# A selective-scan kernel: softplus as one ScalarE function, residual sums as accumulating transfers, stages placed anew

**Profile.** How to read it: one execution, slowest core, us unless ns; L and a number is a source line. 1 busy time by engine, 2 the same in 40 slices (tenths; PEclk the granted TensorE clock), 3 DMA queues, 4 the chain that set the end, 5 groups by cost and what they waited for, 6 DMA issues and landing times. The chain is left out here.

```text
span 1011.0 us, 9248 instructions
## 1 busy us (share of the span) xinstructions
PE 849.2 (84%) x2387; PEld 396.8 (39%) x2387; DVE 916.7 (91%) x984; ACT 752.5 (74%) x1252; POOL 888.6 (88%) x423
## 2 busy tenths in 40 slices
PE   6587788889989898998989898998989899787673
PEld 3233333344444444344434434443434444333242
DVE  4689999999999999999999999999999999999931
ACT  4775867777978878787877878797787878674646
POOL 0379899999999999999999999999999999999731
PEclk9889999999999999999999999999999999989887
DMA  2534444444443545444454544535353545445200
GB/s 68 180 129 147 162 159 162 145 147 158 153 162 124 190 150 164 143 160 148 149 182 140 171 144 140 175 136 179 125 180 126 162 141 159 146 142 173 70 11 31
DMA packets 55894, 144.91 MB, mean 143 GB/s; under 512 B 5114, under 2 KB 22562, under 8 KB 55842
## 3 DMA queue, kind: packets, MB, share of 16 engines
q1 hardware_dynamic: 54466, 144.30, 43.4%
q10 hardware_dynamic: 1376, 0.03, 0.1%
HBM read 139.08 MB, written 5.24 MB: 143 GB/s over the span
## 5 line engine op out<-in xcount | busy, mean ns | idle before, releaser
L311 POOL TENSOR_TENSOR prod<-h,bc 128x1024 f32<-128x1024 f32 x256 | 601.8, 2368 | 50.3 <-DVE h L709 50.2
L709 DVE TENSOR_TENSOR_SCAN h<-da,dbu 128x512 f32<-128x512 f32 x512 | 597.6, 1208 | 28.1 <-ACT da L554 28.1
L762 PE MATMUL y_acc<-prod,ident 128*128 128x512 f32 x1024 | 498.8, 620 | 36.2 <-POOL prod L311 36.1
L554 ACT ACTIVATE da<-dt,neg_a 128x512 f32<-128x512 f32 x512 | 350.2, 686 | 216.1 <-DVE h L709 214.7
L762 PEld LDWEIGHTS y_acc<-prod,ident 128*128 128x128 f32 x1024 | 195.8, 200 | 275.7 <-issue 194.0
L637 DVE TENSOR_TENSOR dbu<-dtu_ps,bc 128x1024 f32<-128x1024 f32 x205 | 246.4, 1202 | 2.2 <-issue 2.2
L820 PE MATMUL misc<-hT,tap_wT 128*128 128x512 f32 (+3 forms) x256 | 124.2, 603 | 3.8 <-ACT hT L376 3.3
L317 POOL TENSOR_TENSOR dbu<-dtu,bc 128x1024 f32<-128x1024 f32 x47 | 112.5, 2393 | 0.0
L820 PEld LDWEIGHTS misc<-hT,tap_wT 128*128 128x128 f32 x256 | 47.9, 192 | 69.8 <-issue 54.3
L303 POOL TENSOR_TENSOR shift<-neg_mean,r 128x16 f32<-128x16 f32 x22 | 5.8, 262 | 57.4 <-ACT r L397 57.4
L758 PE MATMUL y_acc<-xz,diag_d 128*128 128x512 f32 x64 | 32.4, 630 | 23.5 <-DVE yg L648 23.5
(11 more groups left out here) (102 smaller groups left out, 864.9 us busy)
## 6 DMA issues: line engine op xcount, KB each, us to landing
bc<-bc_scratch SPq DMA_DIRECT2D x128, 1024.0 KB, 5.4
xr<-in_L_attn_x SPq DMA_DIRECT2D x16, 256.0 KB, 3.3
out<-o SPq DMA_DIRECT2D x16, 256.0 KB, 5.1
bc_scratch<-low SPq DMA_DIRECT2D x16, 64.0 KB, 5.0
h<-in_L_attn_in_proj_w SPq DMA_DIRECT2D x1, 256.0 KB, 3.7
h<-in_L_attn_out_proj_w SPq DMA_DIRECT2D x1, 128.0 KB
h<-in_L_ffn_W_r SPq DMA_DIRECT2D x1, 64.0 KB
h<-in_L_ffn_W_k SPq DMA_DIRECT2D x1, 64.0 KB
```

Source lines behind the costliest of these rows:

```text
L311: nc.gpsimd.tensor_tensor(prod[:, t % PROD_RING], h[:, t % H_RING], c_row(t), ALU.mult).then_inc(prod_made, 1)
L554: nc.scalar.activation(da[:, half], dt[:, u % 2, half], ACT.Exp, scale=neg_a[:, half, s:s + 1]).then_inc(da_made, 1)
L709: nc.vector.tensor_tensor_scan(h[:, t % H_RING, half], da[:, half], dbu[:, t % DBU_RING, half], 0.0, ALU.mult, ALU.add).then_inc(scanned, 1)
L762: last = nc.tensor.matmul(y_acc[:, half], ident[:], prod[:, t % PROD_RING, half], start=False, stop=(s == S - 1))
```

**Timings so far.**

- median of 3 runs: 1012.65 us
- profiled execution, its own time: 1012.78 us
- its span: 1011.0 us
- PE busy: 849.2 us (84%)
- DVE busy: 916.7 us (91%)
- ACT busy: 752.5 us (74%)
- POOL busy: 888.6 us (88%)
- DMA: 144.91 MB, 143 GB/s on average

**Reference program.**

```python
h = ln(x) * gamma + beta       # of an outer ln(x)
xin, z = split(h @ in_proj_w.T)                 # 256 inner channels each
xc = silu(causal_conv(xin, conv_w, conv_b))     # 4 taps
dt, B, C = split(xc @ x_proj_w.T)               # 8, 16, 16
dt = softplus(dt @ dt_proj_w.T + dt_proj_b)     # 256 channels
# 16 states: h[l] = exp(dt*A) * h[l-1] + dt*xc*B[l];  y = sum over states of h*C
y = (scan(xc, dt, A, B, C) + xc * D) * silu(z)
x1 = x + ln(ln(x) + y @ out_proj_w.T)
r = sigmoid(mix_r(ln(x1)) @ W_r.T);  k = relu(mix_k(ln(x1)) @ W_k.T) ** 2
out = x1 + ln(ln(x1) + r * (k @ W_v.T))   # as the reference nests it
```

**Modification.** Softplus becomes one ScalarE function per half with its own function table, loaded before it and followed by a reload of the exp and ln table; the three GpSimd sums of it go. The residual sums of batches 0 to 13 become transfers that accumulate, issued from GpSimd's queue; those of batches 14 and 15 stay GpSimd additions. `POOL_STATES` grows from 3 to 5 states of 16, and the stages get new places.

```diff
-POOL_STATES = (0, 4, 7)
+POOL_STATES = (0, 3, 6, 8, 12)
...
-    "x_load": (-64, 0), "bc_store": (-13, 0), "out_store": (66, 0),
-
-    "soft_gap": (-10, 0), "soft_sum": (-9, 0), "dt_sum": (-6, 0), "dtu": (-5, 0), "x1_add": (30, 0), "out_add": (65, 0),
-
-    "hn": (-26, 0), "ht": (-24, 0), "conv_out0": (-21, 0), "conv_out1": (-19, 0), "z_out0": (-18, 0),
-    "z_out1": (-17, 0), "silu": (-16, 1), "low": (-14, 0), "dt_out0": (-13, 0), "dt_out1": (-12, 0),
-    "soft_exp": (-12, 1), "soft_ln": (-11, 0), "soft_lin": (-11, 1), "soft_relu": (-7, 1), "dtu_copy": (-2, 1),
-    "x1_scale": (28, 1), "f_scale": (43, 1), "ft": (45, 1), "key_out": (47, 0), "key_sq": (47, 1),
-    "tanh": (48, 1), "o_scale": (62, 1),
-
-    "bn_front": (-48, 2), "gate_y": (18, 2), "take_v": (21, 0), "bn_attn": (22, 0), "bn_mid": (33, 0),
-    "take_o": (50, 0), "bn_out": (51, 0),
-
-    "xproj": (-15, 1), "value": (49, 0), "dt0": (-14, 1), "dt1": (-13, 0), "outproj": (20, 0), "front_tr": (-25, 0),
-    "conv0": (-23, 0), "conv1": (-21, 0), "back_tr": (44, 1), "key": (46, 0), "z0": (-19, 1), "z1": (-18, 1),
-    "gate": (47, 1),
+    "x_load": (-64, 0), "bc_store": (-11, 0), "out_store": (72, 0),
+
+    "dtu": (-6, 0), "x1_add": (29, 0), "out_add": (71, 0),
+
+    "hn": (-26, 0), "ht": (-22, 0), "conv_out0": (-19, 0), "conv_out1": (-17, 0), "z_out0": (-16, 0),
+    "z_out1": (-15, 0), "silu": (-14, 1), "low": (-12, 0), "soft": (-9, 0), "dtu_copy": (-2, 1),
+    "x1_scale": (27, 0), "f_scale": (44, 1), "ft": (47, 1), "key_out": (49, 0), "key_sq": (49, 1),
+    "tanh": (50, 1), "o_scale": (69, 0),
+
+    "bn_front": (-46, 1), "bn_mid": (34, 1), "gate_y": (18, 2), "take_o": (52, 0), "bn_out": (52, 2),
+    "take_v": (21, 2), "bn_attn": (23, 1),
+
+    "value": (51, 0), "xproj": (-13, 1), "outproj": (20, 0), "dt0": (-11, 0), "dt1": (-10, 0), "front_tr": (-23, 0),
+    "conv0": (-21, 0), "conv1": (-19, 0), "back_tr": (46, 1), "key": (48, 0), "z0": (-17, 1), "z1": (-16, 1),
+    "gate": (49, 1),
 }
 
-POINT_AT = {"log_var": (-41, 0), "rstd": (-41, 1), "shift": (-41, 0)}
+POINT_AT = {"log_var": (-39, 0), "rstd": (-39, 1), "shift": (-39, 0)}
 
 MOVED = {
-    ("hn", 1): (-22, 0), ("front_tr", 1): (-17, 0), ("ht", 1): (-16, 0), ("conv0", 1): (-12, 0), ("conv1", 1): (-10, 0),
+    ("front_tr", 0): (-25, 0), ("ht", 0): (-24, 0), ("conv0", 0): (-23, 0), ("conv1", 0): (-21, 0),
+    ("conv_out0", 0): (-21, 0), ("conv_out1", 0): (-19, 0), ("z0", 0): (-19, 1), ("z1", 0): (-18, 1),
+    ("xproj", 0): (-15, 1), ("low", 0): (-14, 0), ("bc_store", 0): (-13, 0), ("dt0", 0): (-14, 1), ("dt1", 0): (-13, 0),
+    ("soft", 0): (-12, 1), ("bn_front", 0): (-48, 2), ("dtu_copy", 0): (1, 0),
+    ("bn_front", 1): (-32, 2), ("log_var", 1): (-23, 0), ("rstd", 1): (-23, 1), ("hn", 1): (-22, 0),
+    ("front_tr", 1): (-17, 0), ("ht", 1): (-16, 0), ("conv0", 1): (-12, 0), ("conv1", 1): (-10, 0),
     ("z0", 1): (-8, 1), ("z1", 1): (-7, 1), ("conv_out0", 1): (-10, 0), ("conv_out1", 1): (0, 1), ("z_out0", 1): (1, 0),
     ("z_out1", 1): (1, 0), ("silu", 1): (1, 1), ("xproj", 1): (2, 1), ("low", 1): (3, 0), ("bc_store", 1): (4, 0),
-    ("dt0", 1): (3, 1), ("dt1", 1): (4, 0), ("dt_out0", 1): (4, 0), ("dt_out1", 1): (5, 0), ("soft_exp", 1): (5, 1),
-    ("soft_ln", 1): (6, 0), ("soft_lin", 1): (6, 1), ("soft_gap", 1): (7, 0), ("soft_sum", 1): (8, 0),
-    ("soft_relu", 1): (10, 1), ("dt_sum", 1): (11, 0), ("dtu", 1): (12, 0), ("dtu_copy", 0): (1, 0),
-    ("log_var", 1): (-23, 0), ("rstd", 1): (-23, 1),
+    ("dt0", 1): (3, 1), ("dt1", 1): (4, 0), ("soft", 1): (5, 0),
 }
-FIRST_SILU, FIRST_SOFTPLUS = (-19, 1), -5
+FIRST_SILU, FIRST_DTU = (-19, 1), -5
 FRONT_WEIGHTS, REST_WEIGHTS, TURN_REST, FIRST_Z_OUT = -46, -30, -24, -18
...
 def pool_makes_at(t):
-    return [made for made in (t + POOL_AHEAD, t + POOL_AHEAD - 1)
-            if 0 <= made < STEPS and by_pool(made) and (made == S) == (made != t + POOL_AHEAD)]
+    made = t + POOL_AHEAD
+    return [made] if 0 <= made < STEPS and by_pool(made) else []
...
+        def sum_ready(engine, sems, u):
+            if u >= 0:
+                engine.wait_ge(*((sems[2], u - BY_ADD + 1) if u >= BY_ADD else (sems[u % 2], 16 * (u // 2 + 1))))
...
+        def dt_ready(engine, u):
+            for half in range(HALVES):
+                engine.wait_ge(drained[bank_of(f"dt{half}", u)], count_of(f"dt{half}", u))
...
                 u = unit_at("out_store", t)
                 if u is not None:
-                    sp.wait_ge(out_made, u + 1)
+                    sum_ready(sp, out_made, u)
...
-                u = unit_at("soft_gap", t)
-                if u is not None and u > 0:
-                    pool.wait_ge(lw_made, 3 * u)
-                    nc.gpsimd.tensor_tensor(soft_l[:], soft_w[:], soft_l[:], ALU.subtract).then_inc(gap_made, 1)
-                u = unit_at("soft_sum", t)
-                if u is not None and u > 0:
-                    pool.wait_ge(e_made, u + 1)
-                    for half in range(HALVES):
-                        pool.wait_ge(drained[bank_of(f"dt{half}", u)], count_of(f"dt{half}", u))
-                    nc.gpsimd.tensor_tensor(dt[:, u % 2], dt[:, u % 2], soft_e[:], ALU.add).then_inc(sum_made, 1)
-                u = unit_at("dt_sum", t)
-                if u is not None and u > 0:
-                    pool.wait_ge(gap_cut, u)
-                    pool.wait_ge(sum_made, u)
-                    nc.gpsimd.tensor_tensor(dt[:, u % 2], dt[:, u % 2], soft_l[:], ALU.subtract).then_inc(dt_made, 1)
                 u = unit_at("dtu", t)
                 if u is not None and u > 0:
-                    pool.wait_ge(dt_made, u + 1)
+                    dt_ready(pool, u)
                     pool.wait_ge(silu_made, u + 1)
                     wait(pool, dtu_copied, u)
+                    wait(pool, dbu_pool, pool_made(S * u - 1))
                     nc.gpsimd.tensor_tensor(dtu[:], dt[:, u % 2], xz[:, u % XZ_RING, 0],
                                             ALU.mult).then_inc(dtu_made, 1)
                 u = unit_at("x1_add", t)
                 if u is not None:
                     pool.wait_ge(x1_scaled, u + 1)
                     x_ready(pool, u)
-                    nc.gpsimd.tensor_tensor(x1[:, u % X1_RING], x1[:, u % X1_RING], xr[:, u % X_RING],
-                                            ALU.add).then_inc(x1_made, 1)
+                    if u < BY_ADD:
+                        nc.gpsimd.dma_start(x1[:, u % X1_RING], xr[:, u % X_RING],
+                                            accum_op=ALU.add).then_inc(x1_made[u % 2], 16)
+                    else:
+                        nc.gpsimd.tensor_tensor(x1[:, u % X1_RING], x1[:, u % X1_RING], xr[:, u % X_RING],
+                                                ALU.add).then_inc(x1_made[2], 1)
                 u = unit_at("out_add", t)
                 if u is not None:
                     pool.wait_ge(o_scaled, u + 1)
-                    nc.gpsimd.tensor_tensor(o[:, u % 2], o[:, u % 2], x1[:, u % X1_RING],
-                                            ALU.add).then_inc(out_made, 1)
+                    sum_ready(pool, x1_made, u)
+                    if u < BY_ADD:
+                        nc.gpsimd.dma_start(o[:, u % 2], x1[:, u % X1_RING],
+                                            accum_op=ALU.add).then_inc(out_made[u % 2], 16)
+                    else:
+                        nc.gpsimd.tensor_tensor(o[:, u % 2], o[:, u % 2], x1[:, u % X1_RING],
+                                                ALU.add).then_inc(out_made[2], 1)
...
-                for half in range(HALVES):
-                    u = unit_at(f"dt_out{half}", t, slot)
-                    if u is not None:
-                        b = bank_of(f"dt{half}", u)
-                        act.wait_ge(filled[b], count_of(f"dt{half}", u))
-                        wait(act, dt_made, u)
-                        nc.scalar.activation(soft_e[:, half], misc[b][:], ACT.Abs,
-                                             bias=dt_bias[:, half:half + 1]).then_inc(abs_made, 1)
-                        nc.scalar.activation(dt[:, u % 2, half], misc[b][:], ACT.Relu,
-                                             bias=dt_bias[:, half:half + 1]).then_inc(drained[b], 1)
-                u = unit_at("soft_exp", t, slot)
-                if u is not None:
-                    act.wait_ge(abs_made, 2 * u + 2)
-                    nc.scalar.activation(soft_e[:], soft_e[:], ACT.Exp, scale=-1.0).then_inc(e_made, 1)
-                u = unit_at("soft_ln", t, slot)
-                if u is not None:
-                    act.wait_ge(e_made, u + 1)
-                    if u == 0:
-                        nc.scalar.activation(soft_l[:], soft_e[:], ACT.Ln, bias=one_col[:]).then_inc(first_ln, 1)
-                    else:
-                        act.wait_ge(dt_made, u)
-                        nc.scalar.activation(soft_w[:], soft_e[:], ACT.Identity, bias=one_col[:]).then_inc(lw_made, 1)
```

(66 more changed lines are left out.)

**Outcome.** Slower: a run takes 2.9% more time than it did.

The changed kernel takes 1041.83 us (median), the kernel before 1012.81 us beside it: a ratio of 1.0288, 95% interval 1.0264 to 1.0311. It is slower by 29 us. The spans of the two profiled executions, 1038.3 and 1011.0 us, differ by 27.3 us.

What follows compares the result with a forecast made beforehand. VectorE and GpSimd were taken to bound the steady steps together. 1013 us less 38, less 5, plus 18 and 2, gave about 990, or 985 with part of the block hidden; range 965 to 1006 us in 8 of 10 cases.

Steps and rivals of the forecast that it cites:

- the sum of what is given back: ScalarE's softplus block and the scan waits behind it: 3.9 us of loads and functions, 15 to 20 us of waiting.
- the softplus block: ScalarE, between a step's two exponentials: VectorE's second scan waits 1 to 1.5 us in each of 15 units, 15 to 20 us.
- ScalarE has room on average: ScalarE over the steady steps: claimed to have room as a whole; no size in us given.
- hidden behind the norm statistics: Softplus step on ScalarE: part of the block hides behind norm statistics placed there, taking the time from about 990 to 985 us.
- 38 us less on VectorE: VectorE in the steady steps: 32 of its products at 1.2 us go to GpSimd, 38 us saved.
- about 30 us net: GpSimd: 66 us less before issuing 28 accumulating transfers; at about 1.29 us each, 30 us net remains.
- 5 us less at the start: First unit: its softplus loses several serial operations before the first scan, about 5 us saved.
- For the tail 2 us more: End of the kernel: the later places of the last stages may cost 2 us.
- The rival that was named: GpSimd held about 5 us by each of 28 accumulating transfers, 140 us against 66 saved: near 1060 us; slower 0.07.
- this price: ScalarE's softplus block: two table loads at 1.28 us each.

**Why the prediction was wrong.**

The prediction was 985 us, faster; the measured time was 1041.83 us against 1012.81 us before.

- **Main cause: where one stage on TensorE was placed.** `xproj`, the product `xc @ x_proj_w.T`, moved behind the first accumulations of the next unit, which wait until VectorE has read the last unit's sum. ScalarE, which copies the result of `xproj` into `low` between two halves of `da`, the factors that VectorE's scans need, then waited 49.5 us in 14 units, where before it had waited 0.0. `da` has one buffer per half, so VectorE's scans stood with it, 1.4 to 5.2 us in each of these units. With `xproj` alone put one step earlier the kernel took 998.49 us, 43 us less than the changed kernel and 14 us less than the one before. That is more than the whole loss.

- **The step that failed** was the sum of what is given back. It held only the softplus block and took every other moved stage at nothing, since ScalarE has room on average. Two more waits of the same kind came with the new table. One is the wait at `low`, above. The other is at `x1_scale`, ScalarE's normalizing pass that makes `x1`, now two steps behind GpSimd's `shift` that it needs instead of five: ScalarE waited 32.6 us there, where before it had waited 0.0, and VectorE about 1.77 us in each of 15 units, 27 us. With the statistics that lead to `shift` one step earlier the kernel took 1023.56 us, 18 us less. An average of busy time says nothing on this: ScalarE was busy 40.3 of 56 us while VectorE waited for it.

- **The block itself** was taken at 15 to 20 us, with some 5 us of it hidden behind the norm statistics. The mechanism was right: VectorE's second scan stood 1.33 us in each of 15 units, 20 us, so the 5 us were not hidden. Its whole effect was larger: with Relu in place of the softplus and no table loads around it the kernel took 1013.57 us, 28 us less, in part since ScalarE's wait at `low` got shorter too (42.8 us). That alone also undoes the loss of 29 us; but 18 us of it stood in the prediction's sum, and the wait behind `xproj` did not.

- **What the change removes was sized rightly.** Expected were 38 us less on VectorE; its `dbu` products fell from 252.8 us (246.4 and 6.4) to 212.1 us (208.5 and 3.6). For GpSimd about 30 us net were expected, with the transfers at the price of an addition; its busy time, the issue of the transfers included, fell by 41.2 us. All of VectorE's saving went into waiting: its idle time for `da` rose by 64.6 us (28.1 to 92.7). With `xproj` and the statistics both one step earlier the kernel took 992.61 us, within the range that had been given: about 20 us less than before, where 28 were forecast.

- **Start and end.** Expected were 5 us less at the start, since the first unit's softplus is shorter. The first `yg` (VectorE's closing product of a unit) came 6.1 us earlier, but the number fits by luck: the first scan started only 1.8 us earlier (38.87 instead of 40.62 us), and the rest was won in the first unit's steps. For the tail 2 us more were expected, and it was 5.3 us. With `xproj` one step earlier it stayed as long (952.07 to 996.8 us, 44.7 us); which of the later places does this was not tried.

- **The rival that was named**, GpSimd held 5 us by each transfer, did not happen. The issue took 0.86 us, and without any transfer the kernel took 1043.07 us, no less than with them.

- **Table loads.** The Trainium skill's page "ScalarE activation tables: per-element evaluation and per-set limits" (section "What a function is on this engine") puts one load of 1283 ns between functions of different sets; the trace agrees, 1283 ns in the mean for all of the loads. The prediction had this price from the trace of the kernel before.

**What to carry to other kernels.**

When a table of places is redone, go through every stage that sits between two links of the recurrence on an in-order engine, and ask of each: what does the engine that feeds it do just ahead of it, and what does *that* wait for? A stage that moves by two steps, as `xproj` did here, can cross such a barrier, and then a saving of 40 us on the busiest engine ends in a kernel that is 29 us slower. Read busy shares for what can be saved, but read the order for what will be.

**What the runs showed of the hardware that was not expected.**

- An accumulating transfer of 256 KB within SBUF, issued from GpSimd's queue, took GpSimd 0.86 us to issue but landed only 7.3 to 7.4 us (median) after issue, beside the loads of `bc` (1 MB, 5.6 us). The Trainium skill, "DMA: Bandwidth & Descriptors", section "Anatomy of one DMA — SWDGE (gpsimd) path", fits 2.0 us plus bytes over 436 GB/s, by which an estimate for 256 KB is 2.6 us. The measured 7.3 us decide for this kernel; how much of the rest is contention was not tried.
- After a transfer of `x1` the next GpSimd products seem slower: the five behind the one at 572.10 us are recorded with 2.62 to 2.64 us each, where 2.36 is usual. The starts say otherwise. The timeline of GpSimd after:

```profile
569.79 2.35 POOL L319 TENSOR_TENSOR prod<-h,bc 128x1024 f32<-128x1024 f32 x1
572.10 0.84 POOL L343 DMA_DIRECT2D x<-xr  x1
572.70 4.94 POOL L319 TENSOR_TENSOR prod<-h,bc 128x1024 f32<-128x1024 f32 x2
577.32 2.64 POOL L325 TENSOR_TENSOR dbu<-dtu,bc 128x1024 f32<-128x1024 f32 x1
579.65 7.30 POOL L319 TENSOR_TENSOR prod<-h,bc 128x1024 f32<-128x1024 f32 x3
586.90 2.35 POOL L325 TENSOR_TENSOR dbu<-dtu,bc 128x1024 f32<-128x1024 f32 x1
```

  The two products from 572.70 us on take 2.31 us each up to the start at 577.32 us, and that one 2.33 us up to the next start, just as the product at 569.79 us took 2.31 us up to the transfer. So the records overlap. Only the last three, 7.25 us up to 586.90 us, are 0.3 us over that pace. So the means over 256 products, 2420 ns with transfers and 2358 ns without, do not price the transfers; GpSimd's busy time does, 847.4 us with them and 857.6 us with 28 additions of 1.27 us in their place. After the transfers of the output the records are not longer (2.35 us). Why the others are longer was not tried.
- The first adds of a unit on TensorE ran at a granted clock of 1.00 in seven of fourteen units of the changed kernel, and at 0.68 (six units) or 0.50 (one) in the mean of the 5.3 us behind `yg` in the other seven. These seven are just the units in which VectorE waited 3.47 us or more at `low`. The 1.7 us that the clock adds to that wait (3.47 against 1.78 us) is the difference between units of 58.9 and 60.6 us.
